# An attention block with group norm: the statistics of a group taken on VectorE, by way of memory, instead of products on TensorE

## The diff under test

The averaging matrix and both products go, with ScalarE's three operations between them. SyncE stores the `bn_stats` results of the tile's 128 channels (12 numbers each) in memory right after `spread_maxima(t, 1)`, waits for the store to land, and reads them back so that each partition holds the 16 channels of its group, 192 numbers. VectorE's `bn_aggr` runs over these, in p = 2, between `side_low` and `shifted` of u = 10. ScalarE adds epsilon and negates the mean in p = 2, and GpSimd's power moves from u = 10 to u = 11. For the first six tiles the stores and reads are queued behind the loads of the weights, and VectorE waits for all of them before `fold(0)`.

```diff
+            def statistics_out(m):
+                wait_passed(s_bn, m.at(2, 2))
+                place = m.k if m.k < AHEAD and m.loop is None else 0
+                sp.dma_start(channel_stats[place, :, :, :], stats[:, place, :, :]).then_inc(s_cdram, 16)
+
+            def statistics_in(m):
+                wait_passed(s_cdram, m.at(16, 16))
+                place = m.k if m.k < AHEAD and m.loop is None else 0
+                of_groups = channel_stats[place, :, :, :].rearrange("(g o c) a s -> g o (c a s)", o=1, c=MEMBERS)
+                sp.dma_start(group_home(m), of_groups.to_broadcast([P // MEMBERS, MEMBERS, 12 * MEMBERS])).then_inc(s_gstats, 16)
+
+            for m in range(AHEAD):
+                statistics_out(Step(None, m))
+            sp.wait_ge(s_cdram, 16 * AHEAD)
+            for m in range(AHEAD):
+                statistics_in(Step(None, m))
...
                 spread_maxima(t, 1)
+                if norm:
+                    statistics_out(t + AHEAD)
+                    statistics_in(t + AHEAD)
                 if proj:
                     load_residual(t - PAIRS)
...
-            group_product(Step(None, 0), AHEAD)
-            group_spread(Step(None, 0), AHEAD)
-            pe.wait_ge(s_vareps, AHEAD)
...
-                    if p == 2 and norm:
-                        pe.wait_ge(s_spread, (t + AHEAD).at(1, 1))
-                    if p == 3 and norm:
-                        pe.wait_ge(s_vareps, (t + AHEAD).at(1, 1))
                     scores(t, par, u + 1, tiles[2])
...
-                    if p == 1 and norm:
-                        last_of_tile_2(t, p, qkv)
-                        group_product(t + AHEAD)
-                    if p == 2 and norm:
-                        last_of_tile_2(t, p, qkv)
-                        group_spread(t + AHEAD)
                     side_of(t, 2 * p + 1)
...
+            def mean_and_variance(m):
+                act.wait_ge(s_stats, m.at(1, 1))
+                act.activation(var_eps[:, 0:1], mean_var[:, 0, 1:2], ACT.Identity, bias=eps[:, 0:1]).then_inc(s_vareps, 1)
+                act.activation(neg_mean[:], mean_var[:, 0, 0:1], ACT.Copy, scale=-1.0).then_inc(s_nmean, 1)
...
-                    if p == 1 and norm:
-                        spreads(t + AHEAD)
                     if p == 2:
                         output(t, 0)
                     if p == 2 and norm:
-                        variance(t + AHEAD)
+                        mean_and_variance(t + AHEAD)
...
+            def aggregate(m):
+                place = m.k if m.k < AHEAD and m.loop is None else 0
+                dve.wait_ge(s_gstats, m.at(16, 16))
                 dve.sem_inc(s_passed["dve"], 1)
-                for i in range(n):
-                    dve.bn_aggr(mean_var[:, i, :], stats[:, i, :, :].rearrange("p a s -> p (a s)")).then_inc(s_stats, 1)
+                dve.bn_aggr(mean_var[:, place, :], group_home(m)).then_inc(s_stats, 1)
...
-            first_spreads(AHEAD)
+            dve.wait_ge(s_gstats, 16 * AHEAD)
+            for m in range(AHEAD):
+                aggregate(Step(None, m))
+            first_variance(AHEAD)
             fold(0)
-            first_variance(AHEAD)
             fold(1)
...
                     if side_groups(t)[2 * p]:
                         side_low(*side_groups(t)[2 * p])
+                    if norm and p == 2:
+                        aggregate(t + AHEAD)
                     shifted(t, u + 2, tiles[1])
...
-                        if u == 10 and norm:
+                        if u == 11 and norm:
                             inverse_spread(t + AHEAD)
```

More of the change, by code:

```diff
@@ L47, in at, with build_attention_block @@
         return a * self.k + b if self.loop is None else self.loop * (STRIDE * a) + (a * self.k + b)
-def build_attention_block(nc, x, norm_w, norm_b, qkv_w, qkv_b, proj_w, proj_b, ident_in, group_in, out):
+def build_attention_block(nc, x, norm_w, norm_b, qkv_w, qkv_b, proj_w, proj_b, ident_in, out):
     B, C, H, W = x.shape
@@ L65, in build_attention_block @@
     AHEAD = CT + 2
+    MEMBERS = C // GROUPS
     SCALE = float(D) ** -0.5
@@ L82, in build_attention_block @@
     inverse_sums = nc.dram_tensor("inverse_sums", [4, HALF], F32, kind="Internal").ap()
+    channel_stats = nc.dram_tensor("channel_stats", [AHEAD, P, 2, 6], F32, kind="Internal").ap()
     with ExitStack() as ctx:
@@ L120, in build_attention_block @@
         ident = sb("ident", [P, P])
-        group_mean = sb("group_mean", [P, P])
         ones = sb("ones", [P, 32])
@@ L139, in build_attention_block @@
         stats = sb("stats", [P, AHEAD, 2, 6])
+        group_stats = sb("group_stats", [P, 12 * MEMBERS])
         mean_var = sb("mean_var", [P, AHEAD, 2])
[L141 to L144, removed]
         var_eps = sb("var_eps", [P, AHEAD])
@@ L174, in x_home, with group_home @@
             return home.rearrange("p a l -> p (a l)").bitcast(F32)
+        def group_home(m):
+            if m.loop is not None or m.k >= AHEAD:
+                return group_stats[:]
+            first = 12 * MEMBERS * (m.k % 2)
+            return (x_res[0], x_res[1], y_tile[0])[m.k // 2][:, first : first + 12 * MEMBERS]
         rows = key_sums_all[:, 0:2].rearrange("p i h l -> p (i h l)").rearrange("p (r c) -> p r c", r=4)
@@ L198, in build_attention_block @@
         s_stats = sem("s_stats")
[L199 to L202, removed]
+        s_cdram = sem("s_cdram")
+        s_gstats = sem("s_gstats")
+        s_nmean = sem("s_nmean")
         s_vareps = sem("s_vareps")
@@ L314, in _ @@
             sp.dma_start(ident[:], ident_in).then_inc(s_setup_in, 16)
-            sp.dma_start(group_mean[:], group_in).then_inc(s_setup_in, 16)
             for m in range(AHEAD):
@@ L413, in _ @@
         def _(pe):
[L414 to L424, removed]
-            group_product(Step(None, 0), AHEAD)
-            group_spread(Step(None, 0), AHEAD)
-            pe.wait_ge(s_vareps, AHEAD)
+            pe.wait_ge(s_setup_in, 16 * 5)
             for t in range(RT):
@@ L749, in exponentials @@
                 act.activation(prob[u % SLOTS], prob[u % SLOTS], ACT.Exp, bias=exp_bias[:, 0:1], scale=SCALE).then_inc(s_exp, 1)
[L751 to L762, removed]
+            def mean_and_variance(m):
+                act.wait_ge(s_stats, m.at(1, 1))
+                act.activation(var_eps[:, 0:1], mean_var[:, 0, 1:2], ACT.Identity, bias=eps[:, 0:1]).then_inc(s_vareps, 1)
+                act.activation(neg_mean[:], mean_var[:, 0, 0:1], ACT.Copy, scale=-1.0).then_inc(s_nmean, 1)
             def normalise(m, x_tile):
                 act.wait_ge(s_rstd, m.at(1, 1))
+                act.wait_ge(s_nmean, m.at(1, 1 - AHEAD))
                 act.activation(norm_bias[:], neg_mean[:], ACT.Copy, scale=rstd[:, 0:1]).then_inc(s_nbias, 1)
@@ L862, in _ @@
             dve.sem_inc(s_sub, 2)
-            dve.wait_ge(s_setup_in, 16 * 6)
+            dve.wait_ge(s_setup_in, 16 * 5)
             def statistics(m, x_tiles_in):
@@ L871, in statistics @@
                         dve.bn_stats(stats[:, i, half, :], x_tile[:, half * HALF : (half + 1) * HALF]).then_inc(s_bn, 1)
-                dve.wait_ge(s_bn, m.at(2, 2 * n))
+            def aggregate(m):
+                place = m.k if m.k < AHEAD and m.loop is None else 0
+                dve.wait_ge(s_gstats, m.at(16, 16))
                 dve.sem_inc(s_passed["dve"], 1)
-                for i in range(n):
-                    dve.bn_aggr(mean_var[:, i, :], stats[:, i, :, :].rearrange("p a s -> p (a s)")).then_inc(s_stats, 1)
[L877 to L886, removed]
+                dve.bn_aggr(mean_var[:, place, :], group_home(m)).then_inc(s_stats, 1)
             def first_variance(n):
-                dve.wait_ge(s_gvar, n)
-                dve.tensor_scalar(var_eps[:, 0:n], tiles[2][:, 0, 8 : 8 + n], EPS, None, ALU.add).then_inc(s_vareps, n)
+                dve.wait_ge(s_stats, n)
+                dve.tensor_scalar(var_eps[:, 0:n], mean_var[:, 0:n, 1], EPS, None, ALU.add).then_inc(s_vareps, n)
             def normalise(i, x_tile):
                 dve.wait_ge(s_rstd, AHEAD)
-                dve.tensor_scalar(x_tile, x_tile, g_mean[:, i : i + 1], rstd[:, i : i + 1], ALU.subtract, ALU.mult).then_inc(s_xnorm, 1)
+                dve.tensor_scalar(x_tile, x_tile, mean_var[:, i, 0:1], rstd[:, i : i + 1], ALU.subtract, ALU.mult).then_inc(s_xnorm, 1)
             fold_scratch = (denom[0][:], denom[1][:], o_raw[0][0][:], o_raw[0][1][:])
@@ L1183 @@
     arrays, args = {}, []
-    channels_per_group = inputs["x"].shape[1] // GROUPS
     constants = {
         "identity": _np.eye(P, dtype=_np.float32),
-        "group_average": _np.kron(_np.eye(P // channels_per_group), _np.full((channels_per_group,) * 2, 1.0 / channels_per_group)).astype(_np.float32),
     }
```

## The computation

```python
xg = x.reshape(B, 32, -1)
xg = (xg - xg.mean(-1, keepdims=True)) * rsqrt(xg.var(-1, keepdims=True) + 1e-5)
h = xg.reshape(B, C, H, W) * norm_w + norm_b
qkv = einsum('oc,bcl->bol', qkv_w, h.reshape(B, C, L)) + qkv_b
q, k, v = heads(qkv)                                   # 8 heads, D = 64
attn = softmax(einsum('bnqd,bnkd->bnqk', q, k) * D ** -0.5)
h = einsum('bnqk,bnkd->bnqd', attn, v)
out = einsum('oc,bcl->bol', proj_w, h) + proj_b + x
```

## Baseline

| What | Before |
|---|---|
| Profiled execution, and its span | 3581.05 us, 3579.0 us |
| Median of runs | 3583.35 us |
| PE, DVE, POOL, ACT busy | 96%, 78%, 76%, 55% |
| Granted TensorE clock, mean | 0.995 |
| Chain that ended last | PE 72%, DMA 14%, SPq 5%, DVE 4%, issue 3% |
| Group products L419 and L424 on PE | 118 records each, 59 products of each, two records to a product |
| bn_aggr over 12 numbers a partition, L875 | 0.21 us (median of 64) |
| z_cols, denom: issue to landing | 2.1 us, 2.9 us |
| neg_rows, the one at 1815.07 us | 2.90 us |
| Weights of qkv, 1024 KB each: issue to landing | 13.0 us |

### Profiler output for the unedited kernel

How to read it: one execution, slowest core, us unless ns; L and a number is a source line. 1 busy time by engine, 2 the same in 40 slices (tenths; PEclk the granted TensorE clock), 3 DMA queues, 4 the chain that set the end, 5 groups by cost and what they waited for, 6 DMA issues and landing times.

```text
span 3579.0 us, 66353 instructions
## 1 busy us (share of the span) xinstructions
PE 3434.7 (96%) x23864; PEld 1443.1 (40%) x23864; DVE 2774.5 (78%) x2807; ACT 1975.3 (55%) x2409; POOL 2716.6 (76%) x1388
## 2 busy tenths in 40 slices
PE   1899999999999999999999999999999999999999
PEld 1443444444444444444444443443444444444443
DVE  7688778777777777777778777777777788777776
ACT  1355555555555555655555555555556556555554
POOL 1277877877877877877878877878778878877775
PEclk9999999999999999999999999999999999999999
DMA  3011222222222222221221222222222221221122
GB/s 95 19 49 38 62 63 58 59 63 56 57 69 55 63 64 54 63 63 55 55 72 54 61 64 57 55 64 62 55 61 66 55 72 55 55 72 43 49 60 89
DMA packets 214799, 213.03 MB, mean 60 GB/s; under 512 B 122016, under 2 KB 122272, under 8 KB 214432
## 3 DMA queue, kind: packets, MB, share of 16 engines
q1 hardware_dynamic: 214432, 208.37, 21.2%
HBM read 173.15 MB, written 34.61 MB: 58 GB/s over the span
## 4 chain that ended last, share of the span: by engine, by line
PE 72%; DMA 14%; SPq 5%; DVE 4%; issue 3%; ACT 1%; POOL 0%; DVEq 0%; ACTq 0%; POOLq 0%
PE pv L546 22%; PE side L444 8%; PE side L445 7%; PE side L446 7%; PE tile L489 7%; DMA shift<-neg_rows 5%; PE tile L530 5%; PE tile L534 4%; PE tile L532 4%; DMA inverse_sums<-z_inv 3%; DMA neg_rows<-neg_both 3%; SPq L358 2%; DMA z_cols<-z_rows 2%; SPq L347 2%; DVE prob_all L1000 2%
## 5 line engine op out<-in xcount | busy, mean ns | idle before, releaser
L1125 POOL TENSOR_TENSOR key_sums_all<-key_sums_all,prob_all 128x1024 f32<-128x1024 f32 x765 | 1806.9, 2362 | 475.6 <-ACT prob_all L749 443.7
L749 ACT ACTIVATE prob_all<-prob_all,exp_bias 128x1024 f32<-128x1024 f32 x1024 | 1174.8, 1147 | 1131.6 <-DVE prob_all L1000 1123.9
L984 DVE TENSOR_REDUCE neg_max<-tile 128x2 f32<-128x1024 f32 x1024 | 1247.0, 1223 | 553.4 <-PE tile L489 551.3
L1000 DVE TENSOR_TENSOR prob_all<-tile,shift 128x1024 f32<-128x1024 f32 x1024 | 1222.8, 1215 | 106.1 <-DMA shift<-neg_rows 89.7
L546 PE MATMUL pv<-prob_all,v 128*64 128x512 f32 x4096 | 939.0, 600 | 0.3 <-ACT o_raw L775 0.3
L1122 POOL TENSOR_TENSOR key_sums_all<-prob_all 128x1024 f32<-128x1024 f32 x128 | 303.2, 2369 | 246.0 <-ACT prob_all L749 246.0
L546 PEld LDWEIGHTS pv<-prob_all,v 128*64 128x64 f32 x4096 | 271.3, 137 | 534.1 <-issue 508.7
L489 PE MATMUL tile<-k_hi,q_hi 64*128 64x512 f16 x2048 | 412.1, 400 | 37.8 <-issue 13.8
L530 PE MATMUL tile<-q_hi,k_hi 64*128 64x512 f16 x2048 | 390.2, 378 | 20.2 <-DVE prob_all L1000 19.8
L444 PE MATMUL side<-h_hi,w_hi 128*128 128x512 f16 x1016 | 389.7, 384 | 1.4 <-DVE w_lo L933 1.4
L534 PE MATMUL tile<-q_hi,k_lo 64*128 64x512 f16 x2048 | 390.0, 378 | 0.0
(11 more groups left out here) (124 smaller groups left out, 3310.1 us busy)
## 6 DMA issues: line engine op xcount, KB each, us to landing
shift<-neg_rows SPq DMA_DIRECT2D x256, 256.0 KB, 4.2
denom<-inverse_sums SPq DMA_DIRECT2D x256, 128.0 KB, 2.9
x_res<-in_x SPq DMA_DIRECT2D x120, 256.0 KB, 4.6
out_y<-y_tile SPq DMA_DIRECT2D x120, 256.0 KB, 3.5
x_norm<-in_x SPq DMA_DIRECT2D x58, 512.0 KB, 3.7
z_cols<-z_rows SPq DMA_DIRECT2D x256, 2.0 KB, 2.1
prob_all<-in_L_conv_qkv_w SPq DMA_DIRECT2D x3, 1024.0 KB, 13.0
o_hi<-in_x SPq DMA_DIRECT2D x4, 512.0 KB, 5.7
```

The source lines that it names most:

```text
L749: act.activation(prob[u % SLOTS], prob[u % SLOTS], ACT.Exp, bias=exp_bias[:, 0:1], scale=SCALE).then_inc(s_exp, 1)
L984: dve.tensor_reduce(neg_max[qh][:, :, j, kh], bank[:], AX_X, ALU.max, negate=True).then_inc(s_maxed, 1)
L1000: dve.tensor_tensor(prob[u % SLOTS], bank[:], shift[qh][:], ALU.add).then_inc(s_sub, 1)
L1125: pool.tensor_tensor(acc, acc, prob[u % SLOTS], ALU.add).then_inc(s_pool, 1)
```

## Timing with the edit

The kernel now needs 0.78% less time.

The kernel after takes 3552.64 us (median of 4 runs, 3548.33 to 3556.69) against 3582.31 us (4 runs) for the kernel before, a ratio of 0.9922 with a 95% interval of 0.9907 to 0.9937. That is 29.7 us faster, inside the range of the forecast and two and a half times the 12 us that it gave.

A forecast was written before the change was run, and what follows sets the result against it. TensorE, 96% busy with 72% of the chain of waits, was taken to bound the steps, with SyncE's transfers up to the shift's landing nearly level. Sum: 3583 - 13 - 5 + 6 = 3571 us, range 3550 to 3598.

The forecast's parts named there:

- The product in p = 2 (the third of a step's four periods) should come off whole, 13 us: Group product on TensorE behind the shift's landing, on TensorE's part of the chain: removing it saves its full 13 us.
- The product in p = 1 lies beside the transfers; a third of it counts: Group product on TensorE beside SyncE's transfers of sums and maxima: removing it saves a third of its time, 5 us.
- The aggregation is perhaps 0.2 us longer, which VectorE's idle time takes up: VectorE's aggregation over 192 numbers in each step: perhaps 0.2 us above the earlier 0.21 us, absorbed by idle time.
- The statistics arrive in time: Store and read back end 4 us after the shift's landing, near 1826.4; VectorE, there near 1826.9, should hardly wait.
- The start loses 6 us: Before the steps, stores stand behind the weights' loads: VectorE goes on at about 40 us, not 34.38, costing 6 us.

## Afterwards

### Why the prediction was right in its direction and too small

The forecast was 3571 us, 12 us faster; 3552.64 us was measured, 29.7 us faster. A second measurement of both kernels gave a ratio of 0.9934, or 24 us. **The main cause has two parts. TensorE no longer carries the two group products, which is worth 0.34 us a step after what the longer aggregation takes back. And SyncE, which now waits for its store to land, issues the two loads of the residual some 4 us later, so that they no longer share the DMA engines with the shift, the row maxima that VectorE needs before it can free the next tiles of scores; TensorE's wait for these tiles fell from 0.57 to 0.17 us a step.** Over the 53 steps that lie in the steady part, these are 18 and 21 us of the 39.4 us gained there; the start and the first four steps lose 5.1 and 6.6 us again, and the last steps and the end gain 4.9.

One change at a time shows the same. With the products gone, an aggregation of 12 numbers and no store or read back in the steps, a step fell from 53.84 to 53.39 us and the time to 0.9945 of the kernel before. With the residual's loads also held until the shift is in, a step took 52.95 us and the time was 0.9876. With the store and the read back in the place of that wait, these were 52.86 us and 0.9897. With the long aggregation, which is the kernel after, they were 53.12 us and 0.9922 (53.07 and 0.9934 the second time). The first difference of the steps is the least sure, since the kept trace of the kernel before is of an execution of 3581.05 us, and the same kernel took some 3570 us (medians) beside these runs.

- **What the forecast did not have: the loads behind the shift.** It followed the path of the statistics and never asked what a wait on SyncE's queue does to the transfers issued behind it. In the kernel before, the residual's loads follow the shift at once, and its second half lands 20.03 us into a step; after, 19.18, at the same issue time. With the products gone and no round trip through memory, the ratio to the kernel before was 0.9945; with one wait added that holds these loads until the shift is in, it was 0.9876, or 25 us less. With the products in place, a store and a wait added to the kernel before gave 0.9971, or 10.8 us. So the store and the read back, which looked like pure cost, give more than they cost (0.9897 against 0.9945); with the long aggregation that they bring, the sum is about level (0.9922 and 0.9934).
- **"The product in p = 2 (the third of a step's four periods) should come off whole, 13 us": no.** It does leave TensorE, and with a short aggregation the piece of the step where it stood falls from 13.08 to 12.80 us. But in the kernel after it is 13.01. The aggregation takes its place, since it delays VectorE's next tile, and TensorE waits for that, and in 16 cases for ScalarE.
- **"The product in p = 1 lies beside the transfers; a third of it counts": no, all of it does.** TensorE reaches the shift's tiles 0.27 us earlier, and since the shift comes earlier still, the gain stays. It stays even with the round trip out and the loads back behind the shift: TensorE then came at the same 21.01 us and waited 0.55 us, where it came at 21.28 and waited 0.57 before. The shift lands 0.21 us earlier there than before (19.82 us); no run shows why.
- **"The aggregation is perhaps 0.2 us longer, which VectorE's idle time takes up": wrong twice.** It took 1.01 us, not 0.4; the estimate had no row for a longer input. And VectorE's 22% of idle time lie elsewhere: right behind the shift it has a queue of tiles that TensorE waits for. Aggregating 12 of the 192 numbers took 0.20 us and gave a ratio of 0.9897, where the kernel after had 0.9922 and, in a second run, 0.9934.
- **The two errors on the products nearly cancel:** 18 us were forecast for both, and 0.34 us in 53 steps are 18 us. The right sum of that term is no sign of a right reading.
- **"The statistics arrive in time": right.** The store lands 0.2 us after the shift, and the aggregation never waits for its data in the steps.
- **"The start loses 6 us": right in size,** 5.1 us at the first product of the key sums. VectorE went on at 41.45 us, not at 40; 5.4 us of the time before that are six aggregations of 0.96 us, which were not in the sum. The four steps behind it, which load no residual and so had nothing to gain at the shift, lost 6.6 us (3.8 in the second run); with the short aggregation they lost 0.7.

What stays open: the kernel before with later loads gained 10.8 us, not the 20 to 30 that I expected, and there the shift landed at 19.53 us and not at 19.2. Fetches of instructions fell into the stretch of the shift in 50 of its 51 steps and in 46 of 51 in the kernel before, but in 6 of 51 in the kernel after. With the loads held, the shift's second half took 3.8 to 3.9 us from issue to landing in the kernels with such a fetch in at most 14 steps, and 4.3 to 4.4 us in the two kernels with one in nearly all, which are also the two with products in these places. In the kernel before itself the shift landed no earlier in the 5 steps without a fetch (20.2 us against 20.0). No run separates whether the fetches are the reason, so a part of the 0.40 us may be due to them and not to the loads.

### What to carry to other kernels

When a change puts a wait into a queue that issues transfers, list what stands behind that wait: a load that starts later can free a transfer ahead of it that the slowest chain needs, and a load that is not urgent should be held until the urgent one has landed. Here one wait in front of two loads of 256 KB was worth 25 us with the products gone; a store and a wait in the same place were worth 10.8 us with the products still there.

An engine that is idle for a fifth of the time may still have none to spare at the place where an instruction is added: look at what stands behind it in the queue and who waits for that. And an instruction whose input grows sixteenfold needs a measured row, not the row of the short one.

### What the runs showed of the hardware

- **A transfer was slowed by one that was issued behind it on the same queue.** The shift's second half took 4.5 us from issue to landing (15.31 to 19.82) with the residual's loads issued 0.7 us behind it, and 3.9 us (15.27 to 19.14) with them held. The Trainium skill, "DMA: Bandwidth & Descriptors", section "Queues, rings and completion order", says that each DMA engine takes a queue's descriptors in ring order, but that a later one may finish its write before an earlier one. From the order alone one would expect no delay of the earlier transfer; the measured 0.6 us decides.
- **`bn_aggr` took longer with a longer input:** 0.20 us over 12 numbers a partition and 1.01 us over 192, so, as an estimate from these two lengths, some 4.5 ns for each further number (0.81 us divided by 180).
- **Small transfers landed later beside fetches of instructions, in some kernels.** In the kernel before, the four transfers of the key sums had landed 5.81 us into a step in the 25 steps without an instruction packet between 1 and 6 us, and at 6.25 us in the 26 steps with one (medians from the packets' and landings' times). With two products added to the kernel after, all 51 steps have such a packet there, and the median is 6.58 us instead of 5.84. VectorE's next tile then starts 0.73 us later and TensorE waits 0.23 us in p = 1, where it did not wait at all. It is not a rule of these traces: in the kernel after, 14 steps have a packet there and land at the same 5.84 us. No run changed the fetches alone, so that they cause the delay is not shown. The page after has them as queues of their own (packets, MB, share):

```profile
q8 instruction: 201, 3.29, 0.4%
q14 instruction: 171, 1.40, 0.1%
```

- Those of the first queue are 16.4 KB a packet (3.29 MB by 201). The Trainium skill, "Runtime: NRT & Kernel Launch", section "Instruction fetch mechanics", tells of refills in blocks of 16 KiB over a DMA queue of the sequencer's own, mostly hidden. The size agrees. What that section calls hidden is the cost to the engine that crosses a block; the later landings here are of other transfers, of which it says nothing.
